# Diagonal LSTM on two chains of images: first four blocks of a chain in one buffer and load, the lead's last step inside the group moments, images split anew

**Profiler page.** The page is one execution under the profiler, slowest core; times in us unless marked ns, Lnnn a source line. Parts: engine busy times, 40 slices in busy tenths (PEclk is TensorE's granted clock), DMA queues, the critical chain, the costliest instruction groups (busy, mean ns, idle before and its releaser), DMA issues.

```text
span 1150.5 us, 23467 instructions
## 1 busy us (share of the span) xinstructions
PE 1084.7 (94%) x9548; PEld 752.1 (65%) x9548; DVE 940.0 (82%) x2324; ACT 732.7 (64%) x1417; POOL 30.6 (3%) x31
## 2 busy tenths in 40 slices
PE   1396999999999999999999999999999999999997
PEld 1155889988776655555444444555566677899996
DVE  8786989899888887886886878687877877888886
ACT  2274677877776665665565556565666777788664
POOL 4000100000000000000000000000000000000011
PEclk9798999999999999999999999999999999999998
DMA  9995232222211312113012021203031122111132
GB/s 363 408 343 175 65 110 80 81 83 93 101 49 63 119 58 77 54 67 137 2 69 106 32 85 49 96 29 114 1 106 54 44 87 79 56 64 63 43 97 55
DMA packets 31066, 110.94 MB, mean 96 GB/s; under 512 B 4592, under 2 KB 8304, under 8 KB 29936
## 3 DMA queue, kind: packets, MB, share of 16 engines
q1 hardware_dynamic: 28368, 105.69, 25.4%
q0 software_dynamic: 2592, 3.77, 2.0%
HBM read 70.06 MB, written 35.62 MB: 92 GB/s over the span
## 4 chain that ended last, share of the span: by engine, by line
PE 76%; DVE 14%; DMA 4%; ACT 3%; issue 1%; SPq 1%; POOL 0%; DVEq 0%; ACTq 0%
PE gate L860 33%; PE gate L846 24%; PE gate L864 8%; PE gate L866 8%; DVE fio L485 2%; DVE stats L366 2%; DVE h_hi L498 2%; DVE x_lo L459 2%; DVE cell_g L487 2%; ACT cell_g L638 1%; DVE h_out L508 1%; DVE h_lo L514 1%; DMA stage<-in_x 1%; DVE x_norm L454 1%; DMA x_raw<-in_x 1%
## 5 line engine op out<-in xcount | busy, mean ns | idle before, releaser
L860 PE MATMUL gate<-h_hi,w_t 128*128 128x384 f16 (+60 forms) x4032 | 548.9, 275 | 6.2 <-DVE h_hi L500 2.9
L625 ACT ACTIVATE fio<-gate,bias,down 128x392 f32<-128x392 f32 (+59 forms) x510 | 306.1, 634 | 231.5 <-PE gate L866 228.9
L860 PEld LDWEIGHTS gate<-h_hi,w_t 128*128 128x128 f16 x4032 | 322.4, 98 | 144.9 <-DVE h_hi L500 5.4
L846 PE MATMUL gate<-x_hi,w_t 128*128 128x8 f16 (+54 forms) x2032 | 358.2, 274 | 0.0
L846 PE MATMUL gate<-x_lo,w_t 128*128 128x8 f16 (+54 forms) x1016 | 267.8, 274 | 0.0
L485 DVE TENSOR_TENSOR fio<-fio,cell_g 128x752 f32<-128x752 f32 (+61 forms) x254 | 176.3, 694 | 107.9 <-ACT cell_g L625 95.7
L864 PE MATMUL gate<-h_lo,w_t 128*128 128x384 f16 (+60 forms) x1008 | 243.4, 275 | 5.3 <-DVE h_lo L514 4.2
L866 PE MATMUL gate<-h_lo,w_t 128*128 128x384 f16 (+60 forms) x1008 | 243.2, 275 | 0.0
L846 PEld LDWEIGHTS gate<-x_hi,w_t 128*128 128x128 f16 x2032 | 177.2, 98 | 70.1 <-issue 3.3
L498 DVE TENSOR_TENSOR h_hi<-fio,cell_g 128x376 f16<-128x376 f32 (+61 forms) x254 | 108.9, 429 | 68.9 <-ACT cell_g L638 63.2
L638 ACT ACTIVATE cell_g<-cell_g 128x376 f32<-128x376 f32 (+61 forms) x254 | 105.7, 416 | 83.7 <-DVE cell_g L487 82.7
(11 more groups left out here) (79 smaller groups left out, 459.2 us busy)
## 6 DMA issues: line engine op xcount, KB each, us to landing
stage<-in_x SPq DMA_DIRECT2D x48, 512.0 KB, 12.3
x_raw<-in_x SPq DMA_DIRECT2D x16, 512.0 KB, 15.1
x_raw<-in_x_diag SPq DMA_DIRECT2D x4, 1024.0 KB, 4.9
out_diag<-x_raw SPq DMA_DIRECT2D x4, 1024.0 KB, 4.1
x_raw<-in_x_diag SPq DMA_DIRECT2D x4, 960.0 KB, 4.7
out_diag<-x_raw SPq DMA_DIRECT2D x4, 960.0 KB, 3.7
x_raw<-in_x_diag SPq DMA_DIRECT2D x4, 896.0 KB, 4.5
out_diag<-x_raw SPq DMA_DIRECT2D x4, 896.0 KB, 4.1
```

The costliest lines, as they stand in the source:

```text
L625: last = nc.scalar.activation(out, banks[c][g][:, 0:n], func, bias=bias[:, g:g + 1], scale=down[:, 0:1])
L846: last = nc.tensor.matmul(out[g][:, 0:m], w_t[:, l, g, IS, :], moving, start=not small(t) and number == 0, stop=t == 0 and number == 2, sk ...
L860: nc.tensor.matmul(out[g], w_t[:, l, g, part, :], h_hi[:, c, a + shift:a + shift + n], start=False, stop=False, skip_group_check=True)
```

**Old kernel.**

- median of 3 runs: 1152.7 us (1152.38 to 1153.83)
- profiled execution, its own time: 1152.28 us
- its span: 1150.5 us
- PE busy: 1084.7 us (94%)
- DVE busy: 940.0 us (82%)
- ACT busy: 732.7 us (64%)
- chain that ended last: PE 76%, DVE 14%, DMA 4%, ACT 3%

**Task.**

```
x: [16, 128, 64, 64] float32
v = group_norm(x, 32 groups of 4 channels, eps 1e-5)          # per image
i_s = w_is (512x128) applied to skew(v) + b_is                # row i shifted right by i, 127 columns
for t in range(127):                                          # scan over the diagonals, all rows at once
    gates = i_s[t] + w_ss[:, :, 0] @ h_shift(down one row) + w_ss[:, :, 1] @ h + b_ss
    o, f, i = sigmoid(gates[:3C]);  g = tanh(gates[3C:])
    c = f * c + i * g
    h = o * tanh(c)
out = x + unskew(h)
```

**Change tried.** The first four blocks of a chain (`HEAD`, 96 + 256 + 384 + 512 columns) share one buffer and come in one load, and each of blocks 1 to 3 is normalised whole, in steps 0, 1 and 2, instead of in two shares of four images. The early store of chain 0's block 0 and the load of its block 3, which stood before image 14 on the sync queue, are gone. The images of ScalarE and TensorE are 4, 8, 10, 12, 14 (before 4, 9, 11, 12, 14), and tables say how many chunks go to each step: all end with the tenth step of the lead, and the first four column sums of TensorE stand inside chain 0's group moments. The lead's eleventh step stands inside chain 1's group moments: its cell update between the means and the variances, its h and splits before the scales.

```diff
+ADD_SIGNALS = 5
+HEAD = 4
-SCALAR_STATS = (4, 9, 11, 12, 14)
+SCALAR_STATS = (4, 8, 10, 12, 14)
-EARLY = {14: 0}
+VECTOR_CHUNKS = (0, 2, 3, 3, 3, 3, 3, 4, 4, 4, 3)
+SCALAR_PIECES = (1, 2, 1, 1, 1, 1, 1, 1, 1, 1, 1)
+TENSOR_CHUNKS = (4, 4, 2, 3, 3, 3, 3, 2, 3, 3, 2)
...
 def shares(k):
-    if k == 0:
+    if k < HEAD:
         return 1
     return 2 if narrow(k) else 3
...
 def share_at(k, i):
-    if k + 1 == NBLK or i >= shares(k + 1):
+    if k == 0 and i + 1 < HEAD:
+        return i + 1, 0, 0, B
+    if k + 1 < HEAD or k + 1 == NBLK or i >= shares(k + 1):
         return None
     bounds = [-(-B * part // shares(k + 1)) for part in range(shares(k + 1) + 1)]
-    return i, bounds[i], bounds[i + 1] - bounds[i]
+    return k + 1, i, bounds[i], bounds[i + 1] - bounds[i]
...
+def x_buffer(c, k):
+    return (max(k - HEAD + 1, 0) + 2 * c) % XBUF
+
+def stay(c, k):
+    return sum(x_buffer(c, j) == x_buffer(c, k) for j in range(k))
+
+def loads_to(c, k):
+    return sum(x_buffer(c, j) == x_buffer(c, k) for j in range(k + 1) if not 0 < j < HEAD) if k >= HEAD else 1
+
+def next_in_buffer(c, k):
+    return next((j for j in range(k + 1, NBLK) if x_buffer(c, j) == x_buffer(c, k)), None)
...
+        def parity(k):
+            return HBUF - 1 if k < HEAD else k % HBUF
...
             def load(c, k):
-                n = OFFSET[k + 1] - OFFSET[k]
                 j = x_buffer(c, k)
-                if c == 1 and j < 2 and k < XBUF:
+                if c == 1 and j < 2 and k < HEAD + XBUF - 1:
                     sp.wait_ge(s_stage_read[STAGES - 1], CHUNKS * (NB // STAGES))
-                if k >= XBUF:
-                    sp.wait_ge(s_store[c][j], 16 * (k // XBUF))
-                sp.dma_start(x_raw[:, c, j, 0:n], x_diag[c, :, OFFSET[k]:OFFSET[k + 1]]).then_inc(s_x[c][j], 16)
+                if stay(c, k):
+                    sp.wait_ge(s_store[c][j], 16 * stay(c, k))
+                end = OFFSET[HEAD if k == 0 else k + 1]
+                sp.dma_start(x_raw[:, c, j, 0:end - OFFSET[k]], x_diag[c, :, OFFSET[k]:end]).then_inc(s_x[c][j], 16)
...
             for m in range(1, B):
                 load_image(m)
-            for k in range(XBUF):
+            load(0, 0)
+            for m in range(B, NB):
+                load_image(m)
+            load(1, 0)
+            for k in (HEAD, HEAD + 1):
                 load(0, k)
-            for m in range(B, NB + 1):
-                if m in EARLY:
-                    store(0, EARLY[m])
-                    load(0, EARLY[m] + XBUF)
-                if m < NB:
-                    load_image(m)
-            for k in range(XBUF):
+            for k in (HEAD, HEAD + 1):
                 load(1, k)
             for c, t in UNITS:
                 k, i = place(t)
-                if i + 1 == BLOCKS[k][1] and not (c == 0 and k in EARLY.values()):
+                if i + 1 == BLOCKS[k][1]:
                     store(c, k)
-                    if k + XBUF < NBLK:
-                        load(c, k + XBUF)
+                    if (next_in_buffer(c, k) or 0) >= HEAD:
+                        load(c, next_in_buffer(c, k))
...
+            group_means(0)            # VectorE; group_stats cut in three at its two waits
+            group_variances(0)
+            late_chunks(VECTOR_CHUNKS[0])
+            group_scales(0)
+            first_block(0)
             for u, (c, t) in enumerate(UNITS):
-                if (c, t) == (1, 0):
-                    start(1)
                 k, i = place(t)
                 share = share_at(k, i)
+                if u + 1 == LEAD:
+                    group_means(1)
                 cell_update(u, c, t)
                 if u > 0 and UNITS[u - 1][0] == c:
                     add_x(c, t - 1)
                 if share:
-                    normalise_first(c, k + 1, *share)
-                elif u < LEAD:
+                    normalise_first(c, *share)
+                elif u + 1 < LEAD:
                     late_chunks(1)
+                if u + 1 == LEAD:
+                    group_variances(1)
...
+                h_and_background(u, c, t)   # h_high, split_low, add_x, h_low, normalise_rest, as before
-                if u < LEAD:
-                    late_chunks(late * (u + 1) // LEAD - taken[0])
+                if u + 1 < LEAD:
+                    late_chunks(sum(VECTOR_CHUNKS[:u + 2]) - taken[0])
+                if u + 1 == LEAD:
+                    group_scales(1)
+                    first_block(1)
...
             def group_sums(c, chunks):   # TensorE, start(c) before
                 pe.wait_ge(s_gm_in, c + 1)
                 nc.tensor.matmul(banks[c][3][:, B:2 * B], gmean[:], dev[:, 0, c * B:(c + 1) * B],
                                  start=True, stop=True).then_inc(s_gm_out, 1)
+                for _ in range(chunks):
+                    column_sums(next(pieces))
                 pe.wait_ge(s_scale, c + 1)
...
                 if t > 0:
                     state_products(u, c, t)
-                if u < LEAD:
-                    for n in range(early + late * u // LEAD, early + late * (u + 1) // LEAD):
-                        column_sums(n)
+                if u + 1 < LEAD:
+                    for _ in range(TENSOR_CHUNKS[u + 1]):
+                        column_sums(next(pieces))
```

More of the change, by code:

```diff
@@ L1 @@
 from contextlib import ExitStack
+from itertools import count
 import concourse.bass as bass
@@ L129, in scalar_images @@
 def scalar_images(k, count):
-    if k == 0 or narrow(k):
+    if k < HEAD or narrow(k):
         return 0
@@ L151, in by_dma @@
     return small(t0) and small(t0 + n - 1) and k + 1 < NBLK
+def x_buffer(c, k):
[6 more added lines that the diff above has]
+    return next((j for j in range(k + 1, NBLK) if x_buffer(c, j) == x_buffer(c, k)), None)
 def dma_adds_to(k):
-    return sum(by_dma(j) for j in range(k % XBUF, k + 1, XBUF))
+    return sum(by_dma(j) for j in range(k % ADD_SIGNALS, k + 1, ADD_SIGNALS))
 def adds_to(k):
@@ L243, in diagonal_lstm_program @@
         s_xlo = [sem(f"x_lo_ready_{c}") for c in range(CH)]
-        s_added = [[sem(f"out_added_by_dma_{c}_{j}") for j in range(XBUF)] for c in range(CH)]
+        s_added = [[sem(f"out_added_by_dma_{c}_{j}") for j in range(ADD_SIGNALS)] for c in range(CH)]
         s_out = [sem(f"out_added_{c}") for c in range(CH)]
@@ L275, in image_ap, with x_block, head_base, share_ap @@
             return whole[:, start:start + size]
-        def x_buffer(c, k):
-            return (k + 2 * c) % XBUF
+        def x_block(c, k):
+            base = head_base(k)
+            return x_raw[:, c, x_buffer(c, k), base:base + OFFSET[k + 1] - OFFSET[k]]
+        def head_base(k):
+            return OFFSET[k] if k < HEAD else 0
+        def share_ap(buf, k):
+            return block_ap(buf[:, head_base(k):MAXBLK], k)
+        def parity(k):
+            return HBUF - 1 if k < HEAD else k % HBUF
         def h_columns(c, t, n):
@@ L299, in load @@
             def load(c, k):
-                n = OFFSET[k + 1] - OFFSET[k]
                 j = x_buffer(c, k)
-                if c == 1 and j < 2 and k < XBUF:
+                if c == 1 and j < 2 and k < HEAD + XBUF - 1:
                     sp.wait_ge(s_stage_read[STAGES - 1], CHUNKS * (NB // STAGES))
-                if k >= XBUF:
-                    sp.wait_ge(s_store[c][j], 16 * (k // XBUF))
-                sp.dma_start(x_raw[:, c, j, 0:n], x_diag[c, :, OFFSET[k]:OFFSET[k + 1]]).then_inc(s_x[c][j], 16)
+                if stay(c, k):
+                    sp.wait_ge(s_store[c][j], 16 * stay(c, k))
+                end = OFFSET[HEAD if k == 0 else k + 1]
+                sp.dma_start(x_raw[:, c, j, 0:end - OFFSET[k]], x_diag[c, :, OFFSET[k]:end]).then_inc(s_x[c][j], 16)
             def store(c, k):
                 if by_dma(k):
-                    sp.wait_ge(s_added[c][x_buffer(c, k)], 16 * dma_adds_to(k))
+                    sp.wait_ge(s_added[c][k % ADD_SIGNALS], 16 * dma_adds_to(k))
                 else:
                     sp.wait_ge(s_out[c], adds_to(k))
-                size = OFFSET[k + 1] - OFFSET[k]
-                sp.dma_start(out_diag[c, :, OFFSET[k]:OFFSET[k + 1]],
-                             x_raw[:, c, x_buffer(c, k), 0:size]).then_inc(s_store[c][x_buffer(c, k)], 16)
+                sp.dma_start(out_diag[c, :, OFFSET[k]:OFFSET[k + 1]], x_block(c, k)).then_inc(s_store[c][x_buffer(c, k)], 16)
             load_image(0)
@@ L371, in chunk_stats, with group_means @@
                                       stats[:, turn % 2].rearrange("p n k -> p (n k)")).then_inc(s_moments, 1)
-            def group_stats(c):
+            def group_means(c):
                 own = slice(c * B, (c + 1) * B)
-                second, variance, power, temp, centre, scale = (
-                    buf[:, own] for buf in (dev[:, 0], dev[:, 1], dev[:, 2], dev[:, 3], mean, rstd))
+                second, centre = dev[:, 0, own], mean[:, own]
                 dve.wait_ge(s_moments, sum(m < (c + 1) * B for m in VECTOR_STATS))
```

(98 more changed lines are left out.)

**Effect.** Change in run time: -0.19%.

| | before | after |
|---|---|---|
| median of 15 runs each | 1152.91 us | 1151.01 us |
| ratio of after to before, 95% interval | | 0.9981 (0.9974 to 0.9988) |
| profiled execution, its own time | 1152.28 us | 1150.57 us |
| its span | 1150.5 us | 1148.8 us |

What follows compares the result with a forecast made beforehand. Bound by the lead's eleven serial steps with VectorE's statistics between them, and by what chain 1's start waits for; 1.9 + 2.1 + 1.3 - 1.0 = 4.3 us, plus about 0.9, gave 5.2 us: 1147.5 us, range 1144.5 to 1150.8.

Steps and rivals of the forecast that it cites:

- whole blocks save 0.14 us for each of nine operations: Normalising in both chains: 2 x 0.28 - 0.42 = 0.14 us saved per operation, nine a chain, 1.3 us.
- chain 1's lighter blocks: Whole blocks in chain 1: about 0.9 us more, on top of the sum of 4.3 us.
- the eleventh step fill the gaps of the moments: Lead's last step, put between chain 1's group moments: overlaps with them, giving back about 0.5 us.
- The wait of 2.10 us for image 15: VectorE's idleness at 92.87, before image 15: gone once the image is no longer awaited, 2.1 us gained.
- 2.01 us earlier and not 5: Sync queue: with block 0's store no longer in front, image 15 should land some 5 us earlier.
- the eleventh step's own work: VectorE's lead ahead of chain 1's moments: loses this work, about 1.9 us gained.
- what the first steps lose: Steps 1 to 3, with all the normalising and the same chunks: some 0.5 us more than they save.
- VectorE as the last to be waited for: Lead's end: VectorE's last aggregate at 101.73, from there group moments alone until chain 1's first matmul at 108.02.
- passes most of a head start on: After about 170 us TensorE is full, its work untouched: a shift of the start should reach the end undiminished.

Runs made afterwards that it cites:

- all three edits: The changed kernel with chain 1's blocks 1 to 3 in two shares, the power ahead of GpSimd's add, two column sums in chain 0's moments: 1149.52 us, ratio 0.9966.

**Why the gain was less than half of the forecast.**

**The main cause.** The kernel took 1151.01 us where 1147.5 had been forecast. Chain 1 starts 3.27 us earlier after the change, and then gives 2.2 us of it back within its first four steps, because its blocks 1 to 3 are normalised and split whole there, on a VectorE that has no free time. With chain 1's blocks in two shares of four images again, and nothing else undone, the head start was kept entirely (3.72 us at its first cell update, 0.47 of them from an earlier start of the lead, 3.73 at chain 0's step 14, 3.72 at step 31) and the kernel took 1149.42 us, ratio 0.9969 for the change's 0.9981. Between chain 1's second and fourth cell update the changed kernel takes 9.49 us with VectorE busy for 8.78; in halves the same steps take 7.27 us with 6.55 busy, as in the kernel before (7.28).

**The forecast said that whole blocks save 0.14 us for each of nine operations, and that chain 1's lighter blocks bring another 0.9 us.** This is the step that failed. The saving in busy time is real: 128 columns cost 0.28 us and 256 cost 0.42, so one wide operation is cheaper than two. The Trainium skill, "VectorE: DVE Perf Modes", section "The TRN2 errata — SBUF-src ops pay a fixed extra latency per instruction", says that an operation that reads from SBUF pays a fixed extra cost per instruction, whatever its size. The traces agree, with 0.28, 0.42 and 0.68 us for 128, 256 and 512 columns. But it was counted as time where it is only busy time. In the kernel before the halves of blocks 2 and 3 stood in steps 3, 4, 7 and 8 of the chain. In steps 3 and 4 of chain 1 they cost little: from the 64 to the 80-column update, where one half stood before and none after, the kernels took 3.84 and 3.51 us, and from the 80 to the 96-column update, again with one half before and none after, both took 4.13. Moved into steps 0 to 2 they lengthened them: chain 1's 32, 48 and 64-column updates are 4.58 and 4.91 us apart, before 3.81 and 3.47. Work was moved from where it was nearly free to where it was not, 2.2 us worse for chain 1 in place of the 0.9 us better. In chain 0 the same blocks stand whole in the lead's first steps. There the lead fell from 1.47 us behind at its first cell update to 3.06 at its fourth; how much of that is the whole blocks was not tested.

**The forecast let the eleventh step fill the gaps of the moments, at a cost of about 0.5 us to them.** They became 1.65 us longer: from their first matmul to chain 1's first it was 102.38 to 108.02 before and is 97.46 to 104.75 after, 5.64 and 7.29 us. The step does fit into VectorE's gaps, but the power of the variances stands on GpSimd behind the add of block 2, which waits for that same step's h. The variances were ready at 99.30, the add was issued at 100.27, and the power began at about 101.1. With the power ahead of the add, that stretch took 5.52 us with the whole step inside, and chain 1 began 5.39 us after the eleventh step's cell update instead of 7.16, 1.77 us less. And with the step done whole and the moments behind it the kernel took 1150.75 us, the same as the change within the noise: the overlap gained nothing on account of this order. The dependence was in the code before the change, but harmless there, because the add was over at 100.91 and the power asked for at 104.4. Both edits together, halves in chain 1 and the power first, took 1147.62 us, ratio 0.9953: close to the 1147.5 us that had been forecast for the change without them. With the halves alone it was 1149.42, and no execution of the one is as slow as the fastest of the other.

**The forecast had the lead start as before.** It started 1.47 us late, a term that the forecast put at nothing. The four column sums inside chain 0's moments took 5.53 us, at a granted clock of 0.50 (1.2 GHz) until nearly 56, and ended at 57.53. The first step's matmuls stand behind them on TensorE, and the first block's split, which they also wait for, had been ready at 55.88, 1.65 us earlier. The trace counts a column sum as two instructions, so that one costs twice what a count of the instructions suggests: the trace of the kernel before has 64 of them for the 32 column sums of images 4, 9, 12 and 14. Step 1 then waited for image 8's moments as well: its cell update came 5.06 us behind the first, for 4.29. How much of this reaches the end stays open. With two column sums instead of four the lead started at 56.64, but its third update came 5.63 us behind the second, for 3.90, since the moments of image 8 had moved there. The execution that was traced took 1150.47 us, no longer than that of the change (1150.57), and the median of ten was 1152.40, which that trace does not explain.

**What held, and what by luck.** The wait of 2.10 us for image 15 is gone, as forecast, and the lead, 2.61 us behind at its ninth step, is 0.28 us ahead at its tenth. But the four parts of image 15 go out only 2.01 us earlier and not 5: they now wait for image 11 to be read (81.37), as the queue had waited for the store before (81.1). No run puts the store back alone, so its share is not shown. The chunks of VectorE end with the tenth step, and the last aggregate starts at 97.03 for 101.36. Chain 1's moments begin 4.92 us earlier, for 1.9 + 2.1 + 1.3 - 0.5 = 4.8 us by the forecast's terms (the eleventh step's own work, the idle time and the wider operations, less what the first steps lose). That these agree is in part luck. The forecast had no late start of the lead, and it had VectorE as the last to be waited for. Before, it was ScalarE, with the moments of image 14; these two lines are from the chain of waits of the kernel before:

```profile
101.94 0.30 ACT moments L681
...
102.38 0.37 PE gate L802 x2
```

VectorE's aggregate had ended at 101.73, 0.65 us ahead of that matmul; after the change it ends 0.06 us ahead of it (97.40 and 97.46), so the new split of the images among the engines gave some 0.6 us that the forecast did not have. The interleaving had no part in chain 1's head start: without it that was 3.77 us. And the stretch after about 125 us passes most of a head start on: with both edits 4.85 us at chain 0's step 14 were still 4.51 at step 31 and 4.6 at the end of the span (1145.9 for 1150.5).

**What to carry to other kernels.**

An operation made wider saves its fixed part only on an engine that is the limit where it stands; before merging background work, look in which steps its halves were hidden, and keep it spread over them. When a serial step is laid inside the waits of another chain of small operations, go through the queue of every engine that takes part, the small ones too: one instruction ahead of the one wanted, waiting for the very step that was to be overlapped, takes the whole gain. A matmul put into a gap has to be priced at the clock granted in that gap, and by how many instructions the trace counts for it.

**What the runs showed of the hardware.**

The lower TensorE clock did not end at the same time with the same work ahead of it. With two column sums in the gap of chain 0's moments and the same instructions on TensorE up to the second step, the granted clock was 1.00 (2.4 GHz) from 56 us in one run and 0.50 (1.2 GHz) until about 61 in another, and four column sums took 3.68 us in the one and 6.14 in the other. With four column sums in the gap it had risen before 57 us in all five traces. The Trainium skill, "TensorE: Matmul & The Clock Gate", section "What's actually happening", says that the clock is throttled by default and released according to how busy the array has been of late. The traces agree: after the change TensorE sat idle for 13.07 us before 50.19 and for 5.72 us before 104.75, and the granted clock was 0.50 behind both.

The times may spread for the same reason. With two column sums, the four executions from 1150.47 to 1151.29 us had a mean granted clock of 0.985 or 0.986 and the six from 1152.04 to 1153.23 one of 0.980 to 0.984; with all three edits, the two at 1147.73 and 1148.94 had 0.986 and the three from 1149.52 to 1150.13 had 0.981 or 0.982. Only one execution of each kernel was traced, so that the late rise is what made the slower ones slow is not shown. The changed kernel's fifteen executions, from 1149.88 to 1151.67 us, had 0.981 to 0.986 without such groups.

The end of the kernel has an open point too. With the halves alone the 3.72 us of head start, still there at a cell update at 1133.96 us, were 2.9 at the end of the span (1147.6 for 1150.5), and the granted clock from 1132 to 1140 us was 0.81 there and 1.00 in the kernel before. But with both edits the clock was 0.69 in that window, and the head start of 4.5 us was kept. So the clock alone does not explain the loss.
